# Attention scores by pairs of heads in the two halves of the array, with the key factor in the exponential

### What does this kernel compute?

```python
x = L0_attn_x                                   # (4, 512, 128)
xn = layernorm(x)
q, k, v = xn @ Wq, xn @ Wk, xn @ Wv
latent = (k + v) @ W_down_kv                    # 32 wide
kh, vh = heads(latent @ W_up_k), heads(latent @ W_up_v)   # 16 heads of 8
scores = clip(einsum('bhqd,bhkd->bhqk', heads(q), kh) / sqrt(128), -1e4, 1e4)
scores = scores * exp(-1e-4 * abs(query - key))
attn = softmax(scores) @ vh ; attention = attn @ Wo
# experts: 8 of them, the best 2 for each of the 2048 tokens, 128 -> 512 -> 128
rest = layernorm(sum_e w_e * (gelu(xn @ W1_e.T + b1_e) @ W2_e.T + b2_e) + xn) * ln_w + ln_b
return x + attention + rest
```

### What was edited?

**Scores.** A head dimension gets 8 partitions in place of 12 (`ROW_STEP`), so a head takes 64 (`HEAD_ROWS`) and two heads lie in the two halves of the 128. A unit is now one key tile of two heads: two products of 128 keys x 512 queries, each over 64 partitions, one in each half of the array, into two banks. There are still 128 units of two products. A group of four heads is four pairs of units (`DUOS`), one pair for each key tile.

**Folds.** Queries are folded twice: `RIGHT` (exp(-rq)) for key tiles 0 and 1, `LEFT` (exp(rq)) for tiles 2 and 3. Keys are not folded; the key's factor, one number for each partition of the exponential, is its `scale`, read from `key_fold`. `mend` is one instruction over both heads' banks, 2 x 128, 2 x 256, 2 x 256 and 2 x 128 columns for tiles 0 to 3. POOL splits RIGHT and keys (nine steps a batch), DVE splits LEFT (five steps a batch: for batches 0 and 1 among the experts, `LEFT_AT`, for 2 and 3 in the attention loop, `LEFT_SPLIT_AT`). SP stacks 18 transfers a batch instead of 12, each into 16 rows of 8 pairs of heads instead of 8 rows of 16 heads; LEFT of batches 0 and 1 after the 8th and 13th store of the experts.

**Outputs** run over all 512 queries at once, after every second unit, and `heads` is on DVE instead of ACT. POOL's four `shift_again` move into the experts (`AGAIN_AT`), and its closing work is put in another order. The numbers that place statistics and projections are new.

```diff
-TURN_AFTER = 4 * GROUP + 1
-HALVES = ((0, 3), (1, 2))
+OUTPUTS_AFTER, HEADS_AFTER, TURN_AFTER, NORMAL_AFTER = 4, 11, 13, 15
-ROW_STEP = 12
+ROW_STEP = 8
+HEAD_ROWS = HD * ROW_STEP
+COUPLES = HEADS // 2
-        probs_fast = shared[:].rearrange("p (q g n) -> p q g n", q=2, g=GROUP)
+        probs_fast = shared[:].rearrange("p (q c h n) -> p q c h n", q=DUO_SLOTS, c=2, h=2)
-        parts = sb("parts", [P, 2, PARTS, S], bf16)
+        parts = sb("parts", [P, 2, 3, PARTS, S], bf16)
-        stacked = sb("stacked", [P, 2, 2, HEADS, S], bf16)
+        stacked = sb("stacked", [P, 2, 3, COUPLES, S], bf16)
-        STATS_AT = (44, 52, 75, 82)
-        PROJECT_GROUPS = (8, 9, 11)
+        STATS_AT = (54, 64, 75, 93)
+        LEFT_SPLIT_AT = {2: 6, 3: 22}
+        PROJECT_GROUPS = (9, 11, 13)
+        def unit(n):
+            duo, couple = divmod(n, 2)
+            return duo // QT, duo % QT, couple
+        def folding(tile):
+            return RIGHT if tile < QT // 2 else LEFT
+        LEFT_AT = (10, 20)
+        AGAIN_AT = (14, 18, 22, 26)
...
+            def stack_rows(b, kind):
+                for part in range(PARTS):
+                    sp.wait_ge(parts_ready[kind], b * PARTS + part + 1)
+                    for n, product in enumerate(PRODUCTS):
+                        if product[kind == KEYS] == part:
+                            sp.dma_start(stacked[n::ROW_STEP, b % 2, kind, :, :],
+                                         parts[:, b % 2, kind, part, :]).then_inc(rows_in[kind][b % 2], 16)
...
                 def scores(n):
...
-                    for k in range(2):
-                        keys = HALVES[half][k] * P
-                        nc.tensor.matmul(ps[:, score_bank(n) + k, :], k_rows[:, b % 2, h, keys:keys + P],
-                                         q_rows[:, b % 2, h, :], start=True, stop=True).then_inc(fast_scores, 1)
+                    for head in range(2):
+                        rows = slice(head * HEAD_ROWS, (head + 1) * HEAD_ROWS)
+                        last = nc.tensor.matmul(ps[:, score_bank(n) + head, :], stacked[rows, b % 2, KEYS, pair, tile * P:(tile + 1) * P],
+                                                stacked[rows, b % 2, fold, pair, :], start=True, stop=True)
+                    last.then_inc(fast_scores, 1)
...
-                        last = nc.tensor.matmul(ps[32 * g:32 * g + VW, OUT_BANK, queries], v_sb[:, b * QT + tile, h, :],
-                                                probs_fast[:, quad % 2, g, k * S + queries.start:k * S + queries.stop],
+                        last = nc.tensor.matmul(ps[32 * g:32 * g + VW, OUT_BANK, :], v_sb[:, b * QT + tile, h, :],
+                                                probs_fast[:, duo % DUO_SLOTS, g // 2, g % 2, :],
...
-                    nc.scalar.activation(probs_fast[:, quad % 2, g, :].rearrange("p (k q) -> p k q", k=2),
-                                         ps[:, score_bank(n):score_bank(n) + 2, :], ACT.Exp).then_inc(fast_probs, 1)
+                    nc.scalar.activation(probs_fast[:, duo % DUO_SLOTS, couple, :, :], ps[:, score_bank(n):score_bank(n) + 2, :],
+                                         ACT.Exp, scale=key_fold[:, tile:tile + 1]).then_inc(fast_probs, 1)
...
+            def split_left(b, step):
+                into, done = parts[:, b % 2, LEFT], PARTS * b
+                if step == 0:
...
+                    nc.vector.tensor_tensor(folded_left[:], qT_sb[:, b * S:(b + 1) * S], fold_sb[:, LEFT, :], ALU.mult).then_inc(left_step, 1)
...
                 def mend(n):
...
+                    both = ps[:, score_bank(n):score_bank(n) + 2, queries]
+                    nc.vector.tensor_tensor(both, both, mend_sb[:, mends].unsqueeze(1).to_broadcast([P, 2, mends.stop - mends.start]),
+                                            ALU.mult).then_inc(fast_fixed, 1)
+                def heads(group):
+                    v.wait_ge(fast_used, QT * (group + 1))
+                    if group:
+                        v.wait_ge(fast_outT, group)
+                    nc.vector.tensor_copy(out_heads[:], ps[:, OUT_BANK, :]).then_inc(fast_heads, 1)
```

### Where does the old version spend its time?

One profiled execution on the slowest core, in us unless ns is written; L12 is line 12 of the kernel. 1 busy time (PEld: TensorE's weight loads), 2 busy tenths in 40 slices (PEclk: granted clock), 3 DMA queues, 4 the chain that ended last, 5 costly groups with the idle time before them and its releaser, 6 DMA issues.

```text
span 288.5 us, 6083 instructions
## 1 busy us (share of the span) xinstructions
PE 247.6 (86%) x2161; PEld 140.0 (49%) x2185; DVE 219.6 (76%) x558; ACT 202.6 (70%) x351; POOL 183.3 (64%) x192
## 2 busy tenths in 40 slices
PE   0794567989999999978999998999989889999983
PEld 0572144879999999942323332223323332332332
DVE  2828986877786777777788889898899668868841
ACT  2546527445666555687998997899979787978950
POOL 9397917655445556958999999999999993000000
PEclk9998669999999999999999999999999999999996
DMA  6993411342222223115311441113300101000001
GB/s 214 455 403 118 152 38 45 109 156 61 73 74 65 73 76 71 40 48 172 103 36 30 133 142 31 30 27 117 123 2 0 40 0 40 0 2 36 2 0 43
DMA packets 14067, 24.40 MB, mean 85 GB/s; under 512 B 2241, under 2 KB 11105, under 8 KB 13649
## 3 DMA queue, kind: packets, MB, share of 16 engines
q1 hardware_dynamic: 11424, 19.05, 18.5%
q0 software_dynamic: 2272, 4.66, 6.4%
q10 hardware_dynamic: 336, 0.25, 0.3%
HBM read 13.01 MB, written 4.65 MB: 61 GB/s over the span
## 4 chain that ended last, share of the span: by engine, by line
PE 63%; DVE 16%; ACT 9%; issue 6%; DMA 3%; another core or an unknown queue 1%; POOL 0%; DVEq 0%; ACTq 0%
PE ps L671 16%; PE ps L652 14%; PE ps L596 11%; PE ps L607 11%; ACT shared L865 8%; DVE ps L1090 4%; PE ps L685 3%; PE ps L516 2%; DVE shared L981 2%; DMA wvl<-w_router 2%; PE ps L585 2%; PE ps L634 1%; DMA shared<-xn_scr,source_i 1%; DVE panels L1076 1%
## 5 line engine op out<-in xcount | busy, mean ns | idle before, releaser
L865 ACT ACTIVATE shared<-ps 128x1024 f32<-128x1024 f32 x128 | 123.8, 1033 | 14.2 <-DVE ps L1090 11.1
L1090 DVE TENSOR_TENSOR ps<-ps,mend_sb 128x128 f32<-128x128 f32 (+3 forms) x256 | 112.6, 495 | 23.5 <-PE ps L652 17.5
L652 PE MATMUL ps<-stacked 128*128 128x512 bf16 x232 | 69.6, 382 | 12.5 <-ACT shared L865 8.6
L671 PE MATMUL ps<-shared,v_sb 128*9 128x256 f32 x1024 | 72.7, 381 | 0.1
L826 ACT ACTIVATE shared<-ps,shared 128x128 f32<-128x128 f32 x156 | 44.4, 369 | 31.5 <-PE ps L596 29.6
L318 POOL DMA_INDIRECT shared<-xn_scr,source_i x39 | 40.9, 1049 | 36.9 <-PE ps L585 28.4
L1001 DVE COPY shared<-panels 128x1156 f32 x39 | 36.9, 947 | 14.7 <-issue 14.7
L652 PEld LDWEIGHTS ps<-stacked 128*128 128x128 bf16 x256 | 17.3, 97 | 53.7 <-ACT shared L865 32.5
L596 PE MATMUL ps<-shared 128*128 128x128 f32 x312 | 41.4, 276 | 1.3 <-DVE shared L1045 0.7
L607 PE MATMUL ps<-shared 128*128 128x128 f32 x312 | 41.3, 275 | 0.3 <-issue 0.3
L671 PEld LDWEIGHTS ps<-shared,v_sb 128*9 128x9 f32 x1024 | 18.7, 89 | 46.8 <-issue 36.1
(11 more groups left out here) (148 smaller groups left out, 246.1 us busy)
## 6 DMA issues: line engine op xcount, KB each, us to landing
stacked<-parts SPq DMA_DIRECT2D x48, 128.0 KB
panels<-weights SPq DMA_DIRECT2D x1, 4624.0 KB, 17.9
y_scr<-y_rows SPq DMA_DIRECT2D x19, 128.0 KB
x_sb<-x_tiles SPq DMA_DIRECT2D x4, 256.0 KB, 4.9
xn_scr<-x_sb SPq DMA_DIRECT2D x1, 1024.0 KB, 8.9
xnT<-x_tiles SPq DMA_DIRECT2D x1, 1024.0 KB
out<-panels SPq DMA_DIRECT2D x4, 256.0 KB, 2.1
shared<-xn_scr,source_i POOLq DMA_INDIRECT x39
```

What stands on the lines that cost most here:

```text
L652: nc.tensor.matmul(ps[:, score_bank(n) + k, :], k_rows[:, b % 2, h, keys:keys + P], q_rows[:, b % 2, h, :], start=True, stop=True).then_in ...
L671: last = nc.tensor.matmul(ps[32 * g:32 * g + VW, OUT_BANK, queries], v_sb[:, b * QT + tile, h, :], probs_fast[:, quad % 2, g, k * S + quer ...
L865: nc.scalar.activation(probs_fast[:, quad % 2, g, :].rearrange("p (k q) -> p k q", k=2), ps[:, score_bank(n):score_bank(n) + 2, :], ACT.Ex ...
L1090: last = nc.vector.tensor_tensor(scores, scores, mend_sb[:, S - reach:], ALU.mult)
```

### What were the times without the change?

| | us |
|---|---|
| median of 3 runs | 288.74 (288.53 to 289.74) |
| the profiled execution, whole | 290.41 |
| its span in the trace | 288.5 |
| PE busy | 247.6 (86%) |
| DVE busy | 219.6 (76%) |
| ACT busy | 202.6 (70%) |
| POOL busy | 183.3 (64%) |

### What did the forecast say?

PE bounded the kernel (8.73 of 8.88 us a group); ACT would next, at 8.10. First exponential 125.97, plus 128.7 and 4.8, last end 260.6, tail 9.8: span 270.4, 18.1 less, so 270.6 us; range 266 to 276.

### Faster or slower?

New time over old: 0.941, so faster.

| | before | after |
|---|---|---|
| median | 288.63 us (288.05 to 289.74, 4 runs) | 271.75 us (271.31 to 272.35, 4 runs) |
| ratio, 95% interval | | 0.941 (0.938 to 0.945) |
| the profiled execution and its span | 290.4, 288.5 | 271.68, 269.4 |
| PE busy | 247.6 (86%) | 225.9 (84%) |
| DVE busy | 219.6 (76%) | 196.0 (73%) |

A forecast was written before the change was run, and what follows sets the result against it.

The forecast's parts named there:

- The bound before: Attention in the kernel before: PE sets the period, with 8.73 us of work in a group of 8.88.
- PE's group: PE's work in an attention group after the change: 6.6 us with score products side by side, 8.35 if not.
- Score pairs: Two half-height products on PE run side by side: 0.22 us a pair, or 0.32 where outputs follow.
- the case without overlap: Rival on PE: the halves don't run side by side, PE's group is 8.35 us, the kernel 280; chance 0.13.
- The exponential: On ACT: scale read from memory adds 0.097 us, so 1.013 each and 8.10 a group, the new period.
- The operand is free: Rival on ACT: reading the scale from memory costs nothing, ACT's group is 7.33 us, the kernel 260.5; chance 0.12.
- ACT does not wait in a plain group: Ring of three score slots: scores, mend and hand-overs take 1.0 to 1.3 us, 1.6 behind outputs, within 2.03.
- Projections and statistics: Waits in attention beside the period: 3.6 us for three projections and 1.2 for four statistics.
- POOL's third sum: Third batch's sum on POOL ends at 199.6, DVE asks for it at 201.5 (unit 75): hidden by 2 us.
- Tail: From the last exponential's end to the kernel's end: 9.8 us in place of 10.7.
- Start and experts: Before attention: DVE's split steps, `shift_again` and SP's transfers put at 0.4 us (0 to 2.5); smaller `stacked` gives back at most 0.4.
- From span to median: Last step of the sum: span 270.4 is 18.1 below 288.5, and 288.74 - 18.1 gives 270.6 us.

The follow-up runs named there:

- The run with one half: Changed kernel with both score products of a unit over the first 64 partitions, second head's scores left out: 282.4 us, ratio 0.980.
- the two runs on the operand: Changed kernel with a constant exponential scale, key's factor left out: 268.26 us; kernel before with a scale of one read from memory: 290.09 us.
- The run with the immediate: Changed kernel with the exponential's scale as a constant of the instruction, key's factor left out: 268.26 us, ratio 0.932.

### Why was the prediction right, point by point?

**The bound before.** PE at 8.73 us a group: right. With `heads` off ACT the group was 8.69 and the time the same.

**PE's group.** Put at 6.6 us, it has 6.97 of its own work: seven of eight pairs are followed after 0.32, not four, and the turn takes 0.59 where the sum had 0.55 (its own rows gave 0.45). The sum for the case without overlap comes to 8.39 by its own terms, not 8.35. Neither moved the forecast, as ACT's group is longer.

**Score pairs.** 0.22 to 0.32 side by side: right. It is 0.32 where outputs or the turn follow; in the run with `heads` on ACT a pair that stands directly behind another starts 0.22 after it (four records in 0.61 us, where two take 0.39). The run with one half gave 282.4, where the rival's sum said 280; its period was put at 8.35 and measured 8.47.

**Mends and `heads` on DVE.** 0.429 and 0.697, 0.683: 0.430, 0.694 and 0.689. The two-bank form cost nothing more.

**The exponential.** 1.013 forecast, 1.010 measured on average; 8.10 a group, 7.95 to 8.18 in the plain groups. This is the step that decided the forecast, and the two runs on the operand carry it: start by start 0.093 us, from 0.904 to 0.997 (0.097 forecast, on 0.916). "The operand is free" fell. Part of the agreement is luck: the bare interval is 0.016 shorter than forecast, 2 us over 127, and late starts that leave no idle time fill nearly all of that.

**ACT does not wait in a plain group.** Right with the operand: 66 in a row. Of the rival's 12.3 us less "about 2" were to be given back, at unit 75 and in the ring. The run with the immediate gave back 8, none of it for POOL's sum. So the rival was mis-sized: its 260.5 came out at 268.26.

**Projections and statistics.** 4.8 forecast. From the first to the last exponential's start it is 133.2 = 127 x 1.010 + 4.9. The wait ahead of the copy was 0.36 where 0.7 was put, the stall by the statistics 0.84 and 0.30 where four of 0.3 were.

**POOL's third sum.** Put at 199.6, it ended at 199.3, DVE came for it at 201.9, and nothing waited.

**Tail.** 9.8 forecast, 9.9 measured, with the last products at half clock as before (a granted clock of 0.55 there, and 0.50 now). In the run with `shift_again` late it was 8.9, at full clock. The forecast took the clock for full up to the last slice, where the profile of before has 6 tenths, so that this term came out is luck too.

**Start and experts**: two terms that were mis-sized and cancelled. "`shift_again` costs nothing with four tiles fetched ahead" was wrong, and the step that failed is that it was priced on POOL, where it found idle time, and not on DVE, whose copies it stretches from 0.76 to 2.4 us next to LEFT steps that have taken DVE's room already. All of start and experts was put at +0.4; the experts alone took +1.9. In exchange the first gather came at 39.86 in place of 42.15, 2.3 earlier, where at most 0.4 was allowed. 1.0 of it is shown: POOL's shorter splitting, given back when the fold returns. The other 1.3 is not the change's: `sel` starts at 25.01 in the profile before and at 23.71 in that of after, but at 23.59 in the kernel before with `heads` on DVE, and between 23.8 and 25.0 in the others. Over the eleven profiles this first stretch differs by 1.4 us, and this one was early. So the first exponential, forecast at 125.97, came at 125.20.

**From span to median.** The span came out at 269.4 against 270.4, and the median at 271.75 against 270.6. The sum took the profiled execution of before to stand 1.7 above its median and kept that; after's stood at its median (271.68 and 271.75). The two misses point in opposite ways, -1.0 in the span and some +2.1 in this step (1.7, and 0.4 more between span and execution), and leave the 1.15 of the median. So the median came within 0.5% by terms that cancelled.

### What carries over to other kernels?

Before taking a microsecond from the engine that sets the pace, look at what the next one has left in its ring: 11.8 us less of exponentials brought 3.9, and 7.3 (from the first one's start to the last one's end) once the statistics, DVE's LEFT steps and the copy of turned attention stood elsewhere. Price a step that moves to another stretch on its neighbours too, whose steps it may stretch, and not only on the engine that runs it; whether the stretch costs anything depends on what stands behind it. The same operand on 128 instructions cost some 1.5 us in a kernel whose pace another engine sets, and 3.5 where its own engine sets it (5.8 with the steps of the others placed for it).

### What did the runs show that I had not expected?

- A DVE copy of 1156 f32 columns grows from 0.76 to 2.4 us, and one on 4 columns from 0.17 to between 1.45 and 1.82, when POOL works beside it. The latter shows in five of the profiles, 1.73 in the kernel before with the operand among them. In all five it ends 0.03 to 0.05 us after a product or sum of POOL over 512 columns; beside POOL's fetches alone it stays at 0.17 to 0.20. No run moved POOL's instructions to test it.
- The last eight products run in 1.16 or in 2.08 us by the granted clock (1.00 or 0.50), in kernels whose tails have the same instructions.
- POOL's splitting in the start delays DVE's routing by 1.0 us for 2.3 us more of its own work, though no wait of one for the other shows.
